# Linear attention of a two-layer block: feature map moved to ScalarE at 32 times the size, key bias as a product, low query half on GpSimd, a new order of slots

**Profile.** The page is one execution under the profiler, slowest core; times in us unless marked ns, Lnnn a source line. Parts: engine busy times, 40 slices in busy tenths (PEclk is TensorE's granted clock), DMA queues, the critical chain, the costliest instruction groups (busy, mean ns, idle before and its releaser), DMA issues.

```text
span 710.7 us, 17372 instructions
## 1 busy us (share of the span) xinstructions
PE 575.2 (81%) x6090; PEld 323.1 (45%) x6090; DVE 536.2 (75%) x1234; ACT 403.8 (57%) x768; POOL 384.4 (54%) x541
## 2 busy tenths in 40 slices
PE   1568787876768799999999888577888787799997
PEld 1245455555535333444344333345555555455554
DVE  5466788788557599889889777468888889666754
ACT  2335777676666556656656545465556564365642
POOL 6443565666448478777776777255666566201000
PEclk9656999999775899999999999788898887899999
DMA  5364332122010000000000000333322221001001
GB/s 166 75 139 123 78 78 53 46 61 64 3 32 1 1 1 0 2 0 0 0 0 0 0 1 0 75 75 76 75 60 66 53 72 32 1 16 30 15 30 30
DMA packets 30152, 28.99 MB, mean 41 GB/s; under 512 B 4179, under 2 KB 26625, under 8 KB 30097
## 3 DMA queue, kind: packets, MB, share of 16 engines
q1 hardware_dynamic: 28256, 25.84, 14.5%
q0 software_dynamic: 976, 2.21, 1.3%
q10 hardware_dynamic: 864, 0.20, 0.1%
HBM read 9.10 MB, written 2.10 MB: 16 GB/s over the span
## 4 chain that ended last, share of the span: by engine, by line
PE 41%; DVE 27%; issue 14%; ACT 6%; POOL 6%; DMA 2%; SPq 1%; DVEq 1%; ACTq 1%; POOLq 0%
DVE Eq L1056 5%; DVE rowmax L923 4%; PE PA L1327 3%; PE PO L1379 3%; PE PB L1688 2%; POOL KS L762 2%; PE PB L1689 2%; PE PA L1335 2%; PE PO L1630 2%; PE PA L1689 2%; PE PA L1688 2%; PE M L1242 2%; DMA Qst<-QS 2%; PE M L1232 2%; PE M L1391 2%
## 5 line engine op out<-in xcount | busy, mean ns | idle before, releaser
L741 POOL TENSOR_SCALAR_AFFINE_SELECT Eq<-Eq 128x512 f32<-128x512 f32 x128 | 78.3, 635 | 80.4 <-ACT Eq L436 80.2
L923 DVE TENSOR_REDUCE rowmax<-PA 128x4 f32<-128x512 f32 x128 | 82.3, 684 | 42.0 <-PE PA L1335 41.5
L762 POOL TENSOR_TENSOR QS<-Eq,QS 128x512 f16<-128x512 f32 x64 | 72.9, 1158 | 39.8 <-ACT QS L498 39.5
L436 ACT ACTIVATE Eq<-PB 128x512 f32<-128x512 f32 x128 | 69.9, 603 | 39.9 <-PE PB L1344 39.7
L662 POOL TENSOR_TENSOR rstd<-veps,halfneg 128x4 f32<-128x4 f32 x33 | 33.5, 1014 | 91.9 <-DVE veps L827 91.9
L762 POOL TENSOR_TENSOR KS<-Eq,KS 128x512 f16<-128x512 f32 x64 | 73.0, 1155 | 12.7 <-ACT KS L498 12.0
L498 ACT CAST QS<-Eq 128x512 f16<-128x512 f32 x64 | 38.7, 616 | 53.2 <-DVE Eq L1056 46.2
L333 ACT ACTIVATE xn<-X,shift,rstd 128x128 f32 (+1 forms) x132 | 54.1, 484 | 14.6 <-POOL shift L664 14.6
L1056 DVE TENSOR_TENSOR Eq<-XN2T,PB 128x512 f32<-128x512 f32 x80 | 53.6, 678 | 9.0 <-PE PB L1513 8.6
L1056 DVE TENSOR_TENSOR Eq<-XN2T,PA 128x512 f32<-128x512 f32 x80 | 53.6, 676 | 8.2 <-PE PA L1513 8.2
L1379 PE MATMUL PO<-Eq,Vpad 128*32 128x128 f32 x1024 | 49.0, 312 | 7.1 <-issue 6.5
(11 more groups left out here) (268 smaller groups left out, 1609.5 us busy)
## 6 DMA issues: line engine op xcount, KB each, us to landing
Qst<-QS SPq DMA_DIRECT2D x64, 128.0 KB, 2.7
Kst<-KS SPq DMA_DIRECT2D x64, 128.0 KB, 2.6
ctxg<-in_ctxT SPq DMA_DIRECT2D x17, 256.0 KB, 3.0
out_x<-X SPq DMA_DIRECT2D x8, 256.0 KB, 2.3
We<-in_We POOLq DMA_DIRECT2D x1, 1280.0 KB, 10.9
X<-in_x SPq DMA_DIRECT2D x1, 512.0 KB, 4.5
Qst<-mT SPq DMA_DIRECT2D x32, 8.0 KB
k<-in_k POOLq DMA_DIRECT2D x1, 256.0 KB, 4.4
```

Source lines behind the costliest of these rows:

```text
L436: nc.scalar.activation(Eq[c % NE][:, :, :].rearrange("s q t -> s (q t)"), PB[c % 2][:, :], ACT.Exp)\
L741: g_.affine_select(out=Eq[c % NE][:, :, :], in_=Eq[c % NE][:, :, :], compare_op=ALU.is_ge, fill=0.0, base=0, pattern=[[0, QUADS], [1, T]], ...
L762: g_.tensor_tensor(xs_lo[e % SPAN], xs[e % 4], xs_hi[e % SPAN], ALU.subtract).then_inc(S["xs_low"], 1)
L923: v.reduce_max(rowmax[:, b, i, :], PA[j][:, :].rearrange("t (q s) -> t q s", q=QUADS), AX.X)\
```

**Starting point.**

- median of 3 runs: 710.75 us (707.16 to 711.01)
- profiled execution: its time: 712.84 us
- its span: 710.7 us
- PE busy: 575.2 us (81%)
- DVE busy: 536.2 us (75%)
- ACT busy: 403.8 us (57%)
- POOL busy: 384.4 us (54%)
- granted TensorE clock, mean: 0.902
- chain that ended last: PE 41%, DVE 27%, issue 14%, ACT 6%, POOL 6%, DMA 2%
- from 510 to 530 us: PE 16.45, DVE 16.52, ACT 11.28, POOL 11.65 us busy of 20; clock 0.84

**Computes.**

```python
x = x + tanh(g_xattn[0]) * L0_xattn(layernorm(x), ctx, ctx, ...)   # softmax attention, causal
x = x + tanh(g_ffn[0])   * L0_ffn(layernorm(x), ...)               # mixture of experts
x = x + tanh(g_xattn[1]) * L1_xattn(layernorm(x), ctx, ctx, ...)   # linear attention, below
x = x + tanh(g_ffn[1])   * L1_ffn(layernorm(x), ...)               # three layers of +-1 weights

def L1_xattn(queries, keys, values, ...):      # 32 sequences, 128 tokens, 16 heads of 8
    Q = (queries @ Wq + bq).reshape(N, Lq, H, -1)
    Kp = (keys @ Wk + bk).reshape(N, Lk, H, -1)
    V = (values @ Wv + bv).reshape(N, Lk, H, -1)
    q, k = elu(Q) + 1, elu(Kp) + 1
    # causal, token by token, per head:
    #   S += outer(k, v);  Z += k;  out = (q @ S) / (q * Z + 1e-6)
    return out.reshape(N, Lq, -1) @ Wo + bo
```

**Modification.** The group bodies are all written out. The feature map is computed at 32 times the size: the high half no longer scales, and the constant 1e-6 of the denominator becomes 32e-6, added by ScalarE. The minimum of the queries moves from VectorE to ScalarE as a Relu of the negated product. The key bias is added by TensorE, as a product of ones with three 16-bit parts of the bias. The low half of the queries moves from VectorE's slot 4 to GpSimd's slot 6. Normalisation, statistics, reciprocals and the sums of keys change slots. GpSimd's causal mask is one instruction for all 128 queries in place of two, and the shift of the normalisation is computed by GpSimd in two steps.

```diff
         def attention_schedule(body):
+            for n in range(GROUPS + 1):
+                body(n if n < GROUPS else None, n - 1 if n else None, n % 2)

 # ScalarE
+                def queries_sides():
+                    act.wait_ge(S["q3_ps"], n + 1)
+                    if n == 0:
+                        act.wait_ge(S["prep_rest"], 2)
+                    else:
+                        act.wait_ge(S["q3_phi"], n)
+                    nc.scalar.activation(zmin["q"], M1[:, :], ACT.Relu, bias=cols[:, 6:7], scale=-1.0).then_inc(S["q3_min"], 1)
+                    nc.scalar.activation(zmax["q"], M1[:, :], ACT.Relu, bias=cols[:, 8:9], scale=SCALE1)\
+                      .then_inc(S["q3_max"], 1)
+                def queries_exp():
+                    act.wait_ge(S["q3_min"], n + 1)
+                    nc.scalar.activation(zexp["q"], zmin["q"], ACT.Exp, bias=cols[:, 9:10], scale=-1.0).then_inc(S["q3_exp"], 1)
                 def q_hi():
                     act.wait_ge(S["q3_phi"], n + 1)
-                    nc.scalar.activation(QS[u][:, 0:3:2, :], phiQ[u][:, :].unsqueeze(1).broadcast_to([128, 2, W]), ACT.Copy,
-                                         scale=SCALE1).then_inc(S["q3_hi"], 1)
+                    nc.scalar.copy(QS[u][:, 0:3:2, :], phiQ[u][:, :].unsqueeze(1).broadcast_to([128, 2, W]))\
+                      .then_inc(S["q3_hi"], 1)
+                def denominators_eps(n, u):
+                    act.wait_ge(S["p4_den"], n + 1)
+                    nc.scalar.activation(dens[u], dens[u], ACT.Identity, bias=cols[:, 7:8]).then_inc(S["p4_eps"], 1)
...
+                    if p == 0 and g is not None:
+                        denominators_eps(g, 1 - u)
...
                     if p == 1:
-                        queries_max()
+                        queries_sides()
+                    if p == 2:
                         values_high()
-                    if p == 2:
                         queries_exp()
                     if p == 3:
+                        ln_norm(n + 1, n + (LN3 + 1), "t3_ps", n + 1, 0, 2)
+                    if p == 4:
+                        keys_max()
+                        keys_exp()
                         q_hi()
-                    if p == 4:
-                        k_exp()
+                    if p == 5:
+                        ln_norm(n + 1, n + (LN3 + 1), "t3_ps", n + 1, 2, GB)
                     if p == 6:
                         place_keys()
-                    if p == 7:
-                        ln_norm(n + 1, n + (LN3 + 1), "t3_ps", n + 1)

 # GpSimd
             def mask_causal(e):
-                last_query = slice(T - 1, T)
-                g_.tensor_tensor(e[:, :, last_query], e[:, :, last_query],
-                                 triT[:, last_query].unsqueeze(1).broadcast_to([T, PLACES, 1]), ALU.mult)
-                return g_.affine_select(out=e[:, :, 0:T - 1], in_=e[:, :, 0:T - 1], compare_op=ALU.is_ge, fill=0.0, base=0,
-                                        pattern=[[0, PLACES], [1, T - 1]], channel_multiplier=-1)
+                return g_.affine_select(out=e, in_=e, compare_op=ALU.is_ge, fill=0.0, base=0,
+                                        pattern=[[0, PLACES], [1, T]], channel_multiplier=-1)
+                def queries_low():
+                    pool.wait_ge(S["q3_hi"], n + 1)
+                    g_.tensor_tensor(QS[u][:, 1, :], phiQ[u][:, :], QS[u][:, 0, :], ALU.subtract).then_inc(S["q3_lo"], 1)
...
-                    if p == 2 and n is not None:
+                    if p == 1 and n is not None:
+                        power(n + (LN3 + 1))
+                    if p == 2 and g is not None and g:
+                        xb_add(bo1, g - 1, "x3_ready", "p4_xb")
+                    if p == 3 and n is not None:
                         phi_q()
-                    if p == 4 and n is not None:
+                    if p == 5 and n is not None:
                         phi_k()
-                    if p == 5 and n is not None:
-                        power(n + (LN3 + 1))
+                    if p == 6 and n is not None:
+                        queries_low()

 # VectorE
-                dve.wait_ge(S["p4_den"], g + 1)
-                step(v.tensor_scalar(dens[u], dens[u], 1e-6, SCALE1, ALU.add, ALU.mult))
...
-                def queries_min(): ...
-                def keys_biased(): ...
-                def queries_low(): ...
                 def keys_min():
-                    dve.wait_ge(S["k3_sum"], n + 1)
+                    dve.wait_ge(S["k3_ps"], n + 1)
...
+                    v.tensor_scalar_min(zmin["k"], M1[:, :], 0.0).then_inc(S["k3_min"], 1)
...
+                    if p == 0 and n is not None:
+                        ln_stats(n + 1, n + (LN3 + 1))
+                    if before and p == 1:
+                        invert(g - 1, u, 0, 1)
+                        invert(g - 1, u, 1, 2)
+                    if before and p == 2:
+                        invert(g - 1, u, 2, 3)
+                    if p == 3 and n is not None:
                         values_low()
                         keys_min()
                     if before and p == 4:
+                        invert(g - 1, u, 3, 4)
                         normalise4(g - 1, u)
-                    if before and p == 6:
+                    if before and p == 7:
                         add_y4(g - 1)
-                    if p == 6 and n is not None:
+                    if p == 7 and n is not None:
                         denominators(n, u)

 # TensorE
                 def queries_values():
...
+                    if n >= 3:
+                        pe.wait_ge(S["x3_ready"], n - 2)
                 def keys():
                     pe.wait_ge(S["q3_max"], n + 1)
                     pe.wait_ge(S["q3_min"], n + 1)
-                    project_by_token(u, Wk1, "k3_ps")
+                    mm(M1[:, :], ONES[:, :], BK[:, :].unsqueeze(1).broadcast_to([128, GB, D]), start=True, stop=False)
+                    for b in range(GB):
+                        last = mm(M1[:, cols_of(b)], ctxg[u][:, cols_of(b)], Wk1[:, :], start=False, stop=b == GB - 1)
+                    last.then_inc(S["k3_ps"], 1)
...
-                    if p == 5 and not known(g, 1):
+                    if p == 6 and not known(g, 1):
                         linear_out(g - 1, GROUPS if n is None else n + 1)
-                    if p == 6 and n is not None:
+                    if p == 7 and n is not None:
                         key_sums()
```

More of the change, by code:

```diff
@@ L17 @@
 from contextlib import ExitStack
+import math
 import numpy as np
@@ L103, in build @@
         rstd = sb("rstd", [T, GB])
-        nmean = sb("nmean", [T, GB])
+        moved = sb("moved", [T, GB])
         shift = sb("shift", [T, GB])
+        zeroT = sb("zeroT", [T, GB])
         xn = sb("xn", [T, GB, D])
@@ L157, in build @@
         BE = sb("BE", [128, PARTS, D], BF16)
+        bkcut = sb("bkcut", [128, D], BF16)
+        BK = sb("BK", [128, D], BF16); ONES = sb("ONES", [128, T], BF16)
         k0 = sb("k0", [D, 2, FF], U8); k1 = sb("k1", [128, FC, FF], U8); k2 = sb("k2", [128, FC, D], U8)
@@ L201, in build, with attention_schedule @@
         LN4 = LN3 + GROUPS + EXTRA
-        TRIPS = (GROUPS - 2) // 2
         def known(n, least):
             return isinstance(n, int) and n < least
[L208 to L221, removed]
+        def attention_schedule(body):
+            for n in range(GROUPS + 1):
+                body(n if n < GROUPS else None, n - 1 if n else None, n % 2)
         def uses(n):
@@ L229, in splits, with stacked4 @@
             return e // SPAN * SPLIT + min(e % SPAN, SPLIT - 1) + 1
+        def stacked4(n):
+            return STACKED4 + (n // 2 + 1) * PER_QUAD
         def column(src):
@@ L287, in next_ctx, with linear_group @@
                 sp.dma_start(ctxg[1 - u][:, :], group(a["ctxT"], n + 1, W)).then_inc(S[f"ctx1_in{1 - u}"], 16)
-            def linear_group(n, g, u, t):
+            def linear_group(n, g, u):
                 if n is None:
@@ L303, in linear_group @@
                     stack(Qst, QS[u], u, q)
-            attention_schedule(sp, linear_group)
+            attention_schedule(linear_group)
             sp.wait_ge(S["ctx1_in0"], 16 * 5)
@@ L324, in parts_read, with ln_norm @@
                     act.wait_ge(STACKED[u][q], count)
-            def ln_norm(i, at, read, reads):
+            def ln_norm(i, at, read, reads, lo=0, hi=GB):
                 act.wait_ge(S["ln_rstd"], at + 1)
@@ L331, in ln_norm @@
                 src = group(X, i)
-                for b in range(GB):
+                for b in range(lo, hi):
                     last = nc.scalar.activation(xn[:, b, :], src[:, b, :], ACT.Identity, bias=shift[:, b:b + 1],
                                                 scale=rstd[:, b:b + 1])
-                last.then_inc(S["normed"], 1)
+                if hi == GB:
+                    last.then_inc(S["normed"], 1)
             def normalised_t(n, count):
@@ L562, in place_keys @@
```

(101 more changed lines are left out.)

26 lines of the change are left out of this document (7 added, 19 removed), and 4 rows, old and new, of the table S.

**Estimate beforehand.** The prediction took the time from a body's first scores to the low half, plus 5.1 us stacking, as the bound: 21.5 us against 19.2. Six bodies +14, first two +4, tail −1: +17 less slack, 726 us, range 705 to 739.

**After the run.** Change in run time: +4.0%.

The changed kernel takes 739.1 us (median of four, 735.75 to 741.01) against 709.34 us of the kernel before on the same chip: 1.040 times as long, 95% interval 1.036 to 1.044. The profiled execution, the quickest of the four, has a span of 734.0 us against 710.7; the profiled execution of before took 712.84 us, 3.5 us above that median.

What follows compares the result with a forecast made beforehand.

Steps and rivals of the forecast that it cites:

- this step: Linear attention: low half of the queries moves from VectorE's slot 4 to GpSimd's slot 6, ending at 16.0, about 16.4 with handovers.
- The relief of VectorE: Linear attention: VectorE loses about 3 us of work a body, which pays only if VectorE sets the period.
- The size of a body: Linear attention, one group of eight slots: low half at about 16.4 plus 5.1 stacking, about 21.5 us against 19.2.
- the first term: TensorE, start of a body: the query product ends 3.5 us after the first scores.
- the six bodies: Linear attention: six group bodies, each 2.3 us longer, together +14 us.
- the rest of the sum: After the query product: ScalarE's and GpSimd's work, high half ending at 11.7, low half starting at 14.9, ending about 16.4.
- The total: Whole kernel: +17 us from bodies and tail, less some slack in handovers; 726 us expected, chance of slower 0.71.
- the first two: Linear attention: the first two bodies, whose queries also wait longer, add +4 us.
- the tail: End of the linear attention: shorter masks take 1 us off (−1).
- slack in the handovers: Unsized deduction from the +17 us, for slack in the handovers that the sum had counted.
- The other side: ScalarE and GpSimd run ahead, low half ready by 11 us, bodies fall to 17 us, end at 697 us; faster 0.20.

**Why the prediction was right, and which term was too small.**

**The main cause.** The change put the low half of the queries two slots later, on GpSimd behind the keys' sum, and that operation closes the loop that a body is: its end, plus 5.1 us of stacking, starts the next body. The kernel before with nothing but that operation moved from slot 4 to slot 6, still on VectorE, took 734.3 us, 26 us more than without the move, the fall of the clock that comes with it included; the changed kernel with it back in slot 4 took 715.5 us on GpSimd and 707.0 us on VectorE, in place of 739.1. TensorE's waits for the stacked queries rose from 4.6 us in all to 43.5. The prediction named this step, and it held.

**The relief of VectorE.** It was to pay only if VectorE set the period. VectorE's busy time fell by 26.4 us, and TensorE's wait for its divided outputs from 13.8 to 3.6 us, but the kernel became slower: the longer loop for the queries took more than that wait gave back. With the low half back on VectorE in slot 4 and the queries' path first on every engine, the changed plan took 693.7 us, 1.9% below the kernel before. That the relief has a part in this is not shown, since the kernel before was not run in the same order. VectorE's work in the kernel before is 16.2 us a body (97.4 us busy in six bodies), close to the 16.4 us that those short bodies last.

**The size of a body, forecast at 21.5 us, measured at 22.5.** Two terms were off, in opposite ways. The step that failed is the first term: the sum took 3.5 us from the first scores to the end of the query product, read from a body of before in which TensorE had come from other work at a granted clock of 1.00 (the last but two of the figures; four of the six bodies of before took 5.1 to 5.6 us):

```profile
495.81:499.50 3.69, 3.69 (x55) 2.30 (x56) 2.37 (x4) 1.98 (x4) 1.57 (x4) 1.00 0.00 0
```

In the changed kernel TensorE comes out of 5.7 us of waiting, the granted clock is 0.50 in the first 4 us, and in the body that starts at 547.98 the product ends after 6.25 us: +2.75 (5.1 to 6.25 us in the six bodies). The Trainium skill, in "TensorE: Matmul & The Clock Gate", section "HAM oscillation — how this bites in real kernels", tells of a kernel that waits for a DMA in each tile and starts every tile at half the clock; this trace agrees, with 0.50 to 0.55 behind the waits of the changed kernel.

On the other side the rest of the sum was too long. It had the high half end at 11.7 us, 8.2 us of ScalarE's work after the product. The path did run there, without a gap of more than 0.11 us, and the queries' sum on GpSimd ended at 560.13, before the high half could start at 560.56 (rows of the changed kernel, ScalarE's and then GpSimd's):

```profile
554.25 0.69 ACT L539 ACTIVATE XN2T<-M,cols 128x512 f32<-128x512 f32 x1 [2.40 <-PE M L1597]
554.83 0.68 ACT L540 ACTIVATE XN2T<-M,cols 128x512 f32<-128x512 f32 x1
...
560.04 0.62 ACT L560 ACTIVATE XN2T<-XN2T 128x512 f32<-128x512 f32 x1
560.56 1.03 ACT L549 CAST QS<-phiQ 128x1024 f16<-128x1024 f32 x1
```

```profile
558.86 1.27 POOL L789 TENSOR_TENSOR phiQ<-XN2T 128x512 f32<-128x512 f32 x1
```

But it lasted 7.3 us (554.25 to 561.59), since most of these instructions start about 0.1 us before the record of the one ahead ends, and the sum added whole durations. From there to the end of the low half it took 4.2 us where the sum, with 0.4 for handovers, had 4.7 (its 14.9 for the start of the low half is 14.8 by its own terms, which changes nothing). With TensorE kept at full clock by added products the low half ended 15.0 us after the scores, where the sum without a fall of the clock said 16.4: −1.4. The two together give the measured 17.8. So the body came out within 1 us in part by luck, as one error hid half of the other. Keeping the clock up, and nothing else, took a body from 22.6 to 20.2 us and the kernel to 720.2 us, so the lowered clock is a second cause, and one that the first brings about.

**The total, forecast at +15, measured at +30 by the medians.** In the profiled spans the six bodies brought +18.8 in place of +14, the first two +6.6 in place of +4, the tail −0.5 in place of −1. The 2 us taken off for slack in the handovers had no ground in a row. The rest lies between executions: the profiled one of the changed kernel is 3.4 us below its median and that of the kernel before 3.5 us above its own. The granted clock differs among them, too: 0.900 on average in the profiled one, 0.873 and 0.871 in those at 740.9 and 741.0 us. The median of 739.1 lies 0.1 us beyond the upper end of the range, 739. So the direction and the path were right, and the size was half of what came: the clock is the largest of the terms that were missing, ahead of the first two bodies, the slack and the spread of executions.

**The other side.** The prediction's way to a faster kernel asked for a low half by 11 us. The changed kernel is far from it, but it exists: with the low half back on VectorE in slot 4, and the exponential, the sum and the high half each put ahead of other work, the low half ended 10.0 us after the first scores, bodies fell to 16.4 us and the time to 693.7 us, where that sentence had put 17 us and 697 us.

**Points off the path.** Writing out the looped bodies of the kernel before changed nothing (709.2 us, ratio 0.9997). The residual sum on GpSimd ahead of the queries' sum, which the prediction left out, is not on the path: moved behind the low half it left the time at 736.7 us (before on the same chip 709.7).

**What to carry to other kernels.**

Where each engine runs in program order and a stage repeats, look for the loop that closes from one round to the next, and add up that loop; an engine can be relieved of work for nothing while that loop gets longer, and one operation moved by two slots cost 4.3 us a round here (19.6 to 23.9 us), the lower clock included. Price TensorE's part of such a loop at the clock that the new wait may leave, not at the clock of the old trace: here the wait that the longer loop opened made the loop longer once more, by 2.4 us a body. And when work is moved out of a loop, check which second loop the move closes: with the transposes and the product put ahead of the first scores, and the residual sum late, the scores waited behind the denominators.

**What the runs showed of the hardware.**

- **A lower clock behind waits of 2 us.** With the low half back on VectorE in slot 4 TensorE stood idle for only 2.1 us before the scores at 528.52, in a stretch with 2.60 us of work in 4.90. Its stretches:

```profile
492.24:496.24 4.00, 4.00 (x56) 2.29 (x56) 3.50 (x14) 2.67 (x5) 1.90 (x3) 1.00 0.02 5
...
523.60:528.50 4.90, 2.60 (x37) 1.86 (x36) 2.94 (x5) 2.22 (x7) 2.83 (x4) 1.00 0.73 181
528.50:532.50 4.00, 3.98 (x53) 2.57 (x54) 3.10 (x13) 2.36 (x4) 1.04 (x2) 0.57 0.03 6
...
546.80:550.80 4.00, 4.00 (x52) 2.55 (x52) 2.81 (x13) 2.36 (x4) 0.75 (x2) 0.50 0.01 2
```

  Five of six such starts, behind waits of 2.1 to 2.8 us, ran at 0.50 to 0.57; the one at 492.24, behind a wait of 2.2 us, kept 1.00, and what sets it apart is not shown. Eight products in that gap kept the clock at 1.00 at all six starts behind them and took the kernel from 707.0 to 697.0 us (each against its own runs of before: 0.994 and 0.982). Over six bodies the granted clock was 0.85 in the kernel before and 0.82 in the changed one; with the queries' path first, over the six bodies from 474.25 us, it was 0.95.

- **VectorE and GpSimd in each other's way.** In the kernel before, the low half on VectorE begins while GpSimd's keys' sum runs (VectorE's row, then GpSimd's):

```profile
488.69 1.39 DVE L1155 SCALAR_TENSOR_TENSOR QS<-phiQ,QS 128x512 f16<-128x512 f32 x1
```

```profile
488.26 1.27 POOL L785 TENSOR_TENSOR phiK<-XN2T 128x512 f32<-128x512 f32 x1
489.48 0.66 POOL L652 TENSOR_TENSOR Eq<-Eq,triT 128x4 f32<-128x4 f32 x1
```

  It takes 1.39 us; where no keys' sum runs beside it, in the kernel before with the low half in slot 6, the same instruction takes 0.68 on average. GpSimd's mask of one column, which runs beside the low half in either kernel, takes 0.66 and 0.67 there and not the usual 0.20. The Trainium skill, in "SBUF — State Buffer", section "Who interferes with whom", says that the port pair shared by the two engines is the only place of contention, and an exclusive lock; these rows fit that. The sum in the prediction took the 1.39 us for VectorE's own work; half of it was this wait.
